# A new order of every engine's blocks in a software pipeline of windowed attention and feed-forward layers

**Profile.** One profiled execution on the slowest core, in us unless ns is written; L12 is line 12 of the kernel. 1 busy time (PEld: TensorE's weight loads), 2 busy tenths in 40 slices (PEclk: granted clock), 3 DMA queues, 4 the chain that ended last, 5 costly groups with the idle time before them and its releaser, 6 DMA issues.

```text
span 674.5 us, 28255 instructions; the slowest of 8 cores (667.1 to 674.5 us)
## 1 busy us (share of the span) xinstructions
PE 630.9 (94%) x10953; PEld 512.4 (76%) x10953; DVE 564.3 (84%) x1418; ACT 543.9 (81%) x1162; POOL 465.7 (69%) x468
## 2 busy tenths in 40 slices
PE   3599998779999999999999999999999999999897
PEld 1267798557778888888888888888888888888686
DVE  6647365799999889989999899998999988889983
ACT  2505543578789999999999999999999999999766
POOL 2494000699987888888888888888888866777420
PEclk9857999799999999999999999999999999999999
DMA  7430000243343322443225332253322422222200
GB/s 194 84 112 2 2 4 7 71 122 83 97 130 100 97 64 66 132 122 95 67 65 154 101 95 66 65 159 95 98 64 65 128 65 65 65 68 66 60 6 17
DMA packets 41585, 54.30 MB, mean 80 GB/s; under 512 B 12266, under 2 KB 19182, under 8 KB 41454
## 3 DMA queue, kind: packets, MB, share of 16 engines
q1 hardware_dynamic: 41454, 52.50, 29.1%
HBM read 19.64 MB, written 0.33 MB: 30 GB/s over the span
## 4 chain that ended last, share of the span: by engine, by line
PE 53%; ACT 12%; issue 6%; POOL 0%; DVE 0%; ACTq 0%; DVEq 0%; POOLq 0%
PE psum L1664 7%; PE psum L1584 6%; PE psum L1678 6%; PE psum L1552 5%; PE psum L1543 5%; PE psum L1545 4%; PE psum L1544 4%; PE psum L1559 4%; PE psum L1636 3%; PE psum L1647 3%; ACT pT L1228 2%; PE psum L1624 2%; ACT L1166 2%; ACT ge L1158 2%; PE psum L1719 1%
## 5 line engine op out<-in xcount | busy, mean ns | idle before, releaser
L1081 POOL TENSOR_TENSOR qkn<-rc,r 128x512 f32<-128x512 f32 x62 | 64.7, 1044 | 53.1 <-DVE r L1466 53.1
L1543 PE MATMUL psum<-wqkv_hi,xs_hi 128*128 128x512 f32 x186 | 91.4, 492 | 3.0 <-ACT vtok L1266 1.5
L1343 DVE TENSOR_TENSOR rc<-psum,tab 128x512 f32<-128x512 f32 x124 | 82.3, 664 | 7.0 <-ACT sq L1191 3.4
L1343 DVE TENSOR_TENSOR rs<-psum,tab 128x512 f32<-128x512 f32 x124 | 84.1, 678 | 0.0
L1115 POOL TENSOR_TENSOR rc<-rc,rs 128x512 f32<-128x512 f32 x62 | 79.5, 1282 | 4.9 <-DVE rs L1343 4.9
L1087 POOL TENSOR_TENSOR rc<-rc,rs 128x512 f32<-128x512 f32 x62 | 79.6, 1284 | 0.1
L1584 PEld LDWEIGHTS psum<-kb,qb 64*32 64x32 f32 x3968 | 58.9, 107 | 25.1 <-issue 25.1
L1129 POOL TENSOR_TENSOR e<-e,rden 128x512 f32<-128x512 f32 x62 | 64.8, 1045 | 17.4 <-DVE rden L1433 17.4
L1411 DVE TENSOR_REDUCE ss<-sq 128x16 f32<-128x1024 f32 x62 | 74.9, 1208 | 0.0
L1545 PE MATMUL psum<-wqkv_hi,xs_lo 128*128 128x512 f32 x186 | 74.4, 400 | 0.0
L1544 PE MATMUL psum<-wqkv_lo,xs_hi 128*128 128x512 f32 x186 | 73.9, 397 | 0.0
(11 more groups left out here) (215 smaller groups left out, 1679.5 us busy)
## 6 DMA issues: line engine op xcount, KB each, us to landing
v<-vtok SPq DMA_DIRECT2D x186, 128.0 KB, 2.4
stage<-in_L_ffn_Wqkv SPq DMA_DIRECT2D x36, 256.0 KB, 3.7
v<-vtok SPq DMA_DIRECT2D x124, 64.0 KB, 2.0
wo_sb<-in_L_ffn_Wo SPq DMA_DIRECT2D x6, 512.0 KB, 5.0
w_sb<-in_L_ffn_W SPq DMA_DIRECT2D x6, 341.0 KB, 4.2
xtok<-in_hidden SPq DMA_DIRECT2D x1, 768.0 KB, 6.0
consts<-in_constants SPq DMA_DIRECT2D x1, 768.0 KB, 12.8
w_sb<-in_L_ffn_W SPq DMA_DIRECT2D x6, 128.0 KB
```

The costliest lines, as they stand in the source:

```text
L1343: last = nc.vector.tensor_tensor(out, by_head, tab[:, u.layer % 2, i, u.t:u.t + 1, :].rearrange("p t (f d) -> p t f d", f=2) .broadcast_to ...
L1543: nc.tensor.matmul(out_bank, xs_hi[:, u.slot, :], wqkv_hi[:, lb, c], start=True, stop=False)
```

**Old kernel.**

| | before |
|---|---|
| median of 3 runs | 673.37 us (673.04 to 743.27) |
| the profiled execution, its own time | 676.33 us |
| its span (slowest core) | 674.5 us (cores 667.1 to 674.5) |
| TensorE products, weight loads | 630.9 us (94%), 512.4 us (76%) |
| VectorE | 564.3 us (84%) |
| ScalarE | 543.9 us (81%) |
| GpSimd | 465.7 us (69%) |

**Task.**

```python
x = L0_attn_hidden_states                      # (2, 2048, 128)
xn = _layernorm(x, axis=-1)
x = x + _L0_attn_ref(xn, ...) + _L0_ffn_ref(xn, ...)

def _L0_ffn_ref(x, ...):
    for i in range(6):
        x = attn_layer(shift_tokens(x), Wqkv[i], q_scale[i], k_scale[i], Wo[i]) + x
        x = ffn_layer(shift_tokens(x), ln_g[i], ln_b[i], W1[i], b1[i], W2[i], b2[i]) + x
    return x

def attn_layer(x, Wqkv, qs, ksc, Wo):          # 16 heads of 64
    q, k, v = split(x @ Wqkv)
    q, k = l2norm(q) * qs, l2norm(k) * ksc     # then rotary tables cos, sin, scale
    # each window of 32 queries sees 64 keys: its own window and the one before, masked
    attn = softmax(8 * q @ k.T + mask)
    return (attn @ v) @ Wo

def ffn_layer(x, g, b, W1, b1, W2, b2):
    a, gate = split(layernorm(x) * g + b) @ W1 + b1
    return a * gelu(gate) @ W2 + b2
```

**Change tried.** In the loop the blocks of each engine stand in another order, with other lags. On TensorE the lags are one more for all blocks but `mask_in`, `scores`, `v_project`, `x_turn` and `gate`; `value` and `ffn_out` run at 9 where they ran at 8, `ffn_out` stands close to `project_out` and `weighted`, products that use parts of the array, and `x_turn` and `gate` stand between `v_project` and `scores`. On GpSimd the lags are counted from another starting point. The drains are rewritten to match; they are cut here. The blocks themselves are unchanged.

```diff
--- before.py
+++ after.py
@@ -1136,18 +1136,22 @@
                                                 rd1[:, t % 2, :].unsqueeze(2).broadcast_to([P, NH, NM]), ALU.mult).then_inc(d_n, 1)
 
                     def step(at):
-                        run(k_normal, at(2))
-                        run(low_and_tables, at(0))
-                        run(x_low, first_half(at(0)))
-                        run(q_sine, at(1))
-                        run(p_normal, at(3))
-                        run(q_normal, at(1))
-                        run(k_sine, at(1))
+                        run(k_sine, at(6))
+                        run(k_normal, at(6))
+                        run(low_and_tables, at(5))
+                        run(q_sine, at(5))
+                        run(x_low, first_half(at(4)))
+                        run(p_normal, at(7))
+                        run(q_normal, at(5))
                     pipeline(step, -1, N_UNITS)
 
...
 
                 @block.scalar
                 def _(act):
@@ -1284,36 +1288,36 @@
                         nc.scalar.copy(p1T[:, t % 2, :, :], psum[:, 2 * 512:4 * 512].rearrange("p (n c) -> p n c", n=PAIRS)).then_inc(d_pT, 1)
 
                     def step(at):
-                        run(k_halo, at(1))
+                        run(ffn_root, fed(at(7)))
+                        run(o_copy, at(5))
+                        run(gelu_set, fed(at(8)))
+                        run(gelu, fed(at(8)))
+                        run(w_high_part, at(1))
                         run(exp_set, fed(at(8)))
                         run(q_square, at(0))
                         run(k_square, at(0))
                         run(exponent, at(2))
+                        run(xn_copy, fed(at(7)))
                         run(x_high, first_half(at(-1)))
                         run(q_copy, at(1))
-                        run(xn_copy, fed(at(7)))
                         run(p_copy, at(3))
-                        run(o_copy, at(4))
+                        run(k_halo, at(0))
                         run(k_copy, at(1))
                         run(qk_root, at(0))
-                        run(gelu_set, fed(at(7)))
                         run(v_copy, at(0))
-                        run(ffn_root, fed(at(6)))
-                        run(gelu, fed(at(7)))
-                        run(w_high_part, at(-1))
                     y_copy()
                     pipeline(step, -1, 1)
                     y_fold_copy()
                     pipeline(step, 1, N_UNITS)
 
...
 
                 @block.vector
                 def _(dve):
@@ -1503,37 +1507,37 @@
                         last.then_inc(fin_add, 1)
 
                     def step(at):
-                        run(subtract, at(2))
-                        run(ffn_add, fed(at(8)))
-                        run(ffn_aggregate, fed(at(6)))
                         run(q_rotate, at(0))
                         run(squares, at(0))
                         run(denominators, at(2))
+                        run(ffn_variance, fed(at(6)))
                         run(guard, at(0))
-                        run(ffn_variance, fed(at(6)))
                         run(reciprocals, at(2))
+                        run(attention_add, tile(at(5)))
                         run(k_rotate, at(0))
-                        run(attention_add, tile(at(5)))
                         newton(at(0), fed(at(6)))
                         run(maximum, at(1))
+                        run(ffn_moments, fed(at(5)))
                         run(ffn_normal, fed(at(6)))
+                        run(subtract, at(1))
+                        run(ffn_aggregate, fed(at(5)))
                         run(hidden, fed(at(7)))
-                        run(ffn_moments, fed(at(5)))
+                        run(ffn_add, fed(at(7)))
                     pipeline(step, -1, N_UNITS)
 
...
 
                 @block.tensor
                 def _(pe):
@@ -1729,37 +1733,39 @@
                         last.then_inc(fin_mm, 1)
 
                     def step(at):
+                        run(value, fed(at(9)))
+                        run(q_project, at(1))
+                        run(k_project, at(1))
+                        run(p_turn, at(4))
+                        run(xn_turn, fed(at(8)))
+                        run(ffn_out, fed(at(9)))
+                        run(q_turn, at(2))
+                        run(project_out, at(6))
+                        run(weighted, at(5))
+                        run(mask_in, at(2))
+                        run(k_turn, at(2))
+                        run(v_project, at(1))
+                        run(x_turn, fed(at(6)))
                         run(gate, fed(at(8)))
-                        run(mask_in, at(2))
-                        run(v_project, at(1))
                         run(scores, at(2))
-                        run(value, fed(at(8)))
-                        run(x_turn, fed(at(6)))
-                        run(q_project, at(0))
-                        run(k_project, at(0))
-                        run(ffn_out, fed(at(8)))
-                        run(p_turn, at(3))
-                        run(xn_turn, fed(at(7)))
-                        run(q_turn, at(1))
-                        run(weighted, at(4))
-                        run(project_out, at(5))
-                        run(k_turn, at(1))
                     y_turn()
                     pipeline(step, -1, 1)
                     y_folds()
                     pipeline(step, 1, N_UNITS)
 
...
 
 # ---- launch: each core has its batch's tokens and its slab's; its output is the slab, of which it owns the end ----
 _SHARED = ["L0_attn_Wqkv", "L0_attn_bqkv", "L0_attn_Wout", "L0_attn_bout", "L0_ffn_Wqkv", "L0_ffn_q_scale", "L0_ffn_k_scale",
```

More of the change, by code:

```diff
@@ L1138, in step @@
                     def step(at):
-                        run(k_normal, at(2))
-                        run(low_and_tables, at(0))
-                        run(x_low, first_half(at(0)))
-                        run(q_sine, at(1))
-                        run(p_normal, at(3))
-                        run(q_normal, at(1))
-                        run(k_sine, at(1))
-                    pipeline(step, -1, N_UNITS)
-                    k_normal(unit(60)); q_sine(unit(61)); p_normal(unit(59)); k_sine(unit(61)); q_normal(unit(61))
-                    k_normal(unit(61)); p_normal(unit(60)); own_normal(0); own_normal(1); p_normal(unit(61)); own_normal(2)
-                    own_normal(3); own_normal(4)
+                        run(k_sine, at(6))
[5 more added lines that the diff above has]
+                        run(q_normal, at(5))
+                    pipeline(step, -1, N_UNITS)
+                    k_sine(unit(56)); k_normal(unit(56)); x_low(unit(58)); q_sine(unit(57)); p_normal(unit(55))
+                    q_normal(unit(57)); k_sine(unit(57)); k_normal(unit(57)); q_sine(unit(58)); p_normal(unit(56))
+                    q_normal(unit(58)); k_sine(unit(58)); k_normal(unit(58)); q_sine(unit(59)); x_low(unit(60))
+                    p_normal(unit(57)); q_normal(unit(59)); k_sine(unit(59)); k_normal(unit(59)); q_sine(unit(60))
+                    p_normal(unit(58)); q_normal(unit(60)); k_sine(unit(60)); k_normal(unit(60)); q_sine(unit(61))
+                    p_normal(unit(59)); q_normal(unit(61)); k_sine(unit(61)); k_normal(unit(61)); p_normal(unit(60))
+                    own_normal(0); own_normal(1); p_normal(unit(61)); own_normal(2); own_normal(3); own_normal(4)
                 @block.scalar
@@ L1307, in _ @@
                     pipeline(step, 1, N_UNITS)
[L1309 to L1316, removed]
+                    o_copy(unit(57)); ffn_root(unit(55)); o_copy(unit(58)); exponent(unit(60)); q_copy(unit(61))
+                    p_copy(unit(59)); xn_copy(unit(55)); own_exponent(0); gelu_set(unit(55)); k_copy(unit(61))
+                    gelu(unit(55)); exp_set(unit(55)); p_copy(unit(60)); o_copy(unit(59)); own_exponent(1); own_p_copy(0)
+                    exponent(unit(61)); ffn_root(unit(57)); o_copy(unit(60)); own_p_copy(1); own_exponent(2)
+                    xn_copy(unit(57)); p_copy(unit(61)); own_exponent(3); gelu_set(unit(57)); gelu(unit(57))
+                    exp_set(unit(57)); own_p_copy(2); ffn_root(unit(59)); own_exponent(4); o_copy(unit(61))
+                    xn_copy(unit(59)); own_p_copy(3); ffn_root(unit(61)); gelu_set(unit(59)); gelu(unit(59))
+                    xn_copy(unit(61)); own_p_copy(4); gelu(unit(61))
                 @block.vector
@@ L1519, in step @@
                         run(ffn_normal, fed(at(6)))
+                        run(subtract, at(1))
+                        run(ffn_aggregate, fed(at(5)))
                         run(hidden, fed(at(7)))
-                        run(ffn_moments, fed(at(5)))
+                        run(ffn_add, fed(at(7)))
                     pipeline(step, -1, N_UNITS)
-                    subtract(unit(60)); own_maximum(0); own_subtract(0); denominators(unit(60)); reciprocals(unit(60))
```

(30 more changed lines are left out.)

**Outcome.** Run time went up by 0.82%.

The changed kernel takes 679.37 us (median of 4 runs, 673.41 us for the kernel before beside it); the ratio is 1.0082, 95% interval 1.0066 to 1.0098. It is slower by a small but clear amount: 0.82% of 673.4 us is 5.5 us, and the two medians stand 6.0 us apart. (One run of each kernel, near 745 us, had one die at a lower clock and is left out of the ratio.)

A forecast was written before the change was run, and what follows sets the result against it. The prediction took TensorE to bound the loop. From 673.4 us it added 8 us for late rotary tables at five layer changes and took off 4 us for waits and drain, giving 677 us, range 665 to 689.

The forecast's parts named there:

- rotary tables made too late: GpSimd's last two tables delay VectorE's first query rotation about 2.2 us; 1.5 to 2 us at five layer changes, +8 us.
- waits won back: TensorE in loop and drain: reordering alone can win back only small waits; all such gains, with the drain, 4 us.
- TensorE bounds the loop, and no work is added or removed: Loop: TensorE's records cover 99.49 of 100 us at full granted clock; its amount of work stays.
- Removes no instruction: Whole kernel: the change removes no instruction; most blocks keep their unit and only trade places with neighbours.
- TensorE's 99.49%: Loop, 350 to 450 us: TensorE's records cover 99.49 of 100 us, against VectorE 91.17 and ScalarE 95.02.
- The row that was taken for a gain to be won: Score products waiting for kb over loop and drain: 0.9 us, an example of the small waits reordering can win back.
- the value projection at 405.50 us: TensorE, waiting for the rotation to free its bank: about 1 us of the tables' delay reaches TensorE there.
- The strongest way to slower: ScalarE's gelu behind gate products holds up the probabilities' next turn about 0.55 us in each of 30 tiles: 690 us.

**Why the prediction was right in number and wrong in cause.**

The forecast was 677 us (665 to 689), the measured time 679.4. It was a sum of two terms, +8 us for rotary tables made too late and -4 us for waits won back, and neither came about: the tables cost nothing, and of the 4 us only the drain's 1.3 us were won. That the result lay in the range is luck.

**The main cause.** The change put the mask product on TensorE ahead of the turns (transposes) of the keys. The turned keys are copied by ScalarE before the score products can read them, so the scores follow the turns' start by 1.4 to 1.5 us in every second unit without other load on ScalarE, before and after the change. TensorE needs other work for that time, and in these units, which have no feed-forward gate product there, it was left with the value projection alone. The later turns also made ScalarE late, and with it the gelu and the hidden values, so that the feed-forward output products waited another 0.12 us in each tile. With the mask product back behind the turns in the changed kernel the output products waited nowhere, and the scores only where ScalarE copies weights. It took 3.9 of the 5.5 us out of the stretch from the scores of unit 10 to those of unit 59 (410.42 to 406.53 us; 404.89 before the change), and the ratio fell from 1.0082 to 1.0044. Adding that swap alone to the kernel before put 3.5 us into the same stretch (408.38 us) and gave 1.0049. It is shown both ways.

**The rest** sat in the units in which ScalarE also copies weights. There ScalarE runs from the copy of the values to the copy of the turned keys without a pause, and the changed order ends one long copy right ahead of each of its two table loads (for the gelu and for the exponential). With the mask product back and the small halo copy (the keys of the window before) put between the weight copy and the load, units 10 to 59 took 404.97 us and the kernel 675.17 beside 675.34 (ratio 1.0002). With these two moves the stretch between units 10 and 59 is within 0.1 us of the kernel before. The trace puts the gain of the second at the load: the weight copy gave way after 0.51 us instead of 0.63, and the halo copy took 0.43 us at either place. A pair of such units still takes 16.69 us against 16.63; that remainder was not tried, since the run that also moved the gelu's load met another wait.

Step by step:

- *TensorE bounds the loop, and no work is added or removed.* Right for the products of the loop: with its waits gone the new order takes 16.40 us for two units without weight copies, the old one 16.42. The products on half of the array's columns stand together no more than before, as the query turns lie between the feed-forward output and the other two: two such units have three stretches of them in either order, besides the scores. "Removes no instruction" missed three of ScalarE's 61 table loads, of 1.28 us each, which the new drain leaves out. And TensorE's 99.49% did not mean that the other engines had time to spare: a unit with a weight copy on ScalarE took 8.90 us against 8.69 already before.
- *"Reordering it alone can win back only small waits", 4 us with the drain.* Wrong in sign. The drain gained 1.3 us, the loop lost 5.5 between units 10 and 59 alone. The prediction looked only at which waits stood in the profile and could be removed, and not at which work filled the time between a product and the one that depends on it through ScalarE. The mask product stood there, and its 0.22 us was that filling. The row that was taken for a gain to be won, six waits of the scores for the copied keys, 0.9 us in all, showed a chain with no time to spare.
- *The next layer's tables, a unit later, delay the first query rotation by 2.2 us at five layer changes, 8 us together.* This is the step that failed outright. It took the query rotation at 402.80 us for that of the unit whose weight rounding began at 402.59 us. It was the rotation of the unit before, so the tables had a whole unit more: in the changed kernel they end 4.7 to 5.0 us before the first rotation that reads them at four of the five layer changes, and 20.8 us before it at the first. With the tables alone made one unit earlier the kernel was not 8 us faster but slower (ratio 1.0141). The working had a slip as well: the value projection at 405.50 us comes 2.1 us behind the start of the second operation of the rotation at 403.41 and 1.4 behind its end, not 1.35 behind its start; it changes nothing, as there was no delay to pass on. At no layer change is a unit of the changed kernel longer than others of its class.
- *The strongest way to slower, the gelu holding up the next turn of the probabilities, 690 us.* Nothing of this size came: with the mask product back a light pair takes 16.40 us, gate and gelu where the change put them. What came of it is the smaller wait of 0.12 us a tile at the output products. When the gelu's table load was put ahead of ScalarE's copies of the values and of the weighted sums, ScalarE did hold TensorE up, at the feed-forward value product, 0.8 us in each tile, and the kernel took 694.9 us.

So the range and the direction held by luck: a real loss had about the size of an imagined one. The Trainium skill, page "ScalarE: Activation LUTs", section "What ACT_TABLE_LOAD costs", says that back-to-back activations overlap by about 93 ns; the traces agree roughly, with a 0.59 us copy followed 0.48 us later by the next, 0.11 us of overlap. The same section adds about 1,380 ns of drain to a load of about 1,283 ns. The load is 1.28 us in these traces, but no further 1.38 us show beside it: the next operation starts 1.29 us after the load's start, and the one ahead of the load loses the 0.12 to 0.13 us of its overlap. The measurement decides: by these traces a load costs about 1.4 us in all.

**What to carry to other kernels.**

In a saturated software pipeline, look at each chain "product, copy on another engine, dependent product" and add up what stands between its two ends in the issuing engine's list, in each kind of step separately. An item moved from inside the chain to in front of it can cost up to its own length, though the profile before shows no wait (0.22 us moved, 0.18 us lost in a light unit of the kernel before). Before pricing a block that runs "one step later", settle which unit each engine's block in the trace belongs to, by a layer change or another mark. And move blocks that feed each other together: GpSimd's block that rounds the weights, put one unit earlier without ScalarE's copy that feeds it, cost 164 us (843.46 against 679.37).

**What the runs showed of the hardware.**

A copy of ScalarE of 0.59 to 0.62 us lets the next operation start 0.48 to 0.51 us after its own start, but a table load starts only after 0.61 to 0.63 us. So the operation ahead of a load loses its overlap. Putting the 0.41 us halo copy there gave 0.13 us a pair of units, because it had had no overlap at its old place either: it took 0.43 us at both. An operation that overlaps with the one behind it where it stands now would gain nothing by such a move, by the same figures; no run tried one.
